# The first attention of a decoder in one stream of quads, with the feed-forward mean taken from statistics

## The chip, the cores and the metric

The kernel runs on one core of one Trainium2 chip. The metric is the device time of one execution in microseconds (us), the median of the runs shown. The engines are named as in the profile: PE is TensorE's matmul and PEld its weight load, DVE VectorE, ACT ScalarE, POOL GpSimd, SP SyncE, whose queue issues most DMAs.

## What is computed

The reference is a decoder with four layers of three sublayers each, on x of 4 batches (B) x 256 tokens (S) x 256 channels, in float32. Each sublayer ends with a residual sum and a layer norm. Two sublayers matter here.

The first is a causal self-attention with 16 heads of 16 channels. Per batch and head: `softmax(q kT)` over the keys at or before each query, times v; then the heads side by side go through an output projection with bias. The scores are large, so the exponential is computed precisely: with y the distance of a score from its row's maximum, y is rounded to whole steps, and exp(y) is exp(rounded part) times exp(rest). The rounded part gets a constant shift, which cancels in the division by the row's sum.

The third is a feed-forward layer with quantised weights and activations: `gelu(x_q w1 + b1)`, a layer norm of each token's 1024 hidden values (which needs their mean and variance), a rounding to 8 bits, and a product with w2.

## The kernel before

**Layout.** The 1024 tokens are 8 tiles (NT) of 128 rows (P); `x_tok` holds them by token, `x_T` by channel (two halves of 128, DC). Each sublayer is a `run()` of a few blocks. A block holds one program per engine; all engines meet in a barrier at its start and end. Within a block the order on each engine is written out by hand, and engines wait for each other's semaphore counts. Weights alternate between two arenas; the next sublayer's are loaded during the present one.

**The start block** (`start`, L3645) has SP issue the three inputs, wait for POOL's constants, issue the first sublayer's weights (`L0Attention.load`, L551) and wait for the inputs. POOL first zeroes the padded weights (L547 to L549). Query weights go in groups of four heads, each head padded from 16 to 32 rows; `load` fetches group 0 by `group_load` (L538), two DMAs of 64-byte pieces.

**Keys and values** (`keys_and_values`, block at L698) are summed in three bfloat16 pieces, with DMAs through memory (L663 to L688) and 1536 matmuls (L763). At its end DVE and ACT add the biases, and SP puts the keys, head by head, at 32-row places with 16 DMAs (L695), and waits for them to land.

**The attention block** (L800) first transposes v (L830). Then a loop over 4 groups of 4 heads: PE projects the group's queries (L840), ACT (L878) and DVE (L898) add the bias, SP reloads the one buffer of query weights for the next group, and POOL copies the group's keys into a zeroed buffer (L817) in which every head has all 128 rows. Then 16 units (one head of one batch) run through a pipeline:

- PE computes a unit's scores (L226), 128 rows deep, two query tiles, the first of 128 keys, the second of 256.
- DVE masks and takes the negated row maximum in one operation (L580), shifts by it (L586), rounds (`quarter`, L149), subtracts the rounded part (L151). ACT takes two exponentials (L155, L156). DVE multiplies them and sums the rows (L598), and inverts the sum (L264).
- PE transposes the probabilities (L285), ACT copies them (L294), PE multiplies them with v (L332), and DVE scales the result into `attended` (L346).

Between these engines there are two buffers for scores and exponents and three for probabilities. In DVE's order, unit s runs to its subtraction, then unit s-1 is multiplied, then an older unit's values are copied. At a group's end the pipeline runs empty.

`turn_attended` (L496) and `linear_tail` (L451, L449; residual L409) close the sublayer. In the feed-forward, `l0_ffn_hidden` (L1471) has PE multiply (L1480), DVE scale (L1492), ACT take the gelu and sum each row by its accumulator (L1509), and DVE take statistics of each half row (L1499). `QuantisedFfn.leave` (L1333) combines these statistics into mean and variance (L1354) and takes the negated mean from ACT's row sums (L1357).

Of the kernel before, what the change touches and what calls it, by code (L numbers as in the profile page):

```python
# [20 lines left out]
B, S, D = 4, 256, 256  # L21
# [103 lines left out]
class PreciseExp:  # L125
# [11 lines left out]
    SHIFTS = (-6.5, -6.625)  # L137
# [378 lines left out]
class L0Attention:  # L516
# [8 lines left out]
    def __init__(self, core, arena):  # L525
# [3 lines left out]
        self.wq = a.take(DC, self.R * 32)  # L529
# [7 lines left out]

    def group_load(self, core, sp, i):  # L538
        w = core.dram["L0_attn_w_qkv"].rearrange("(c p) (s g r d) -> p c s g r d", p=P, s=3, r=self.R, d=self.HD)
        for c in range(DC):  # L540
            dst = self.wq[:, c, :].rearrange("p (r e) -> p r e", e=32)[:, :, 0:self.HD]
            sp.dma_start(dst, w[:, c, 0, i, :, :]).then_inc(core.group_loaded[self.arena].sem, 16)
# [8 lines left out]
    def load(self, core, sp):  # L551
# [12 lines left out]
        self.group_load(core, sp, 0)  # L564
        core.loaded[self.arena].base += 16 * self.n_loads


    ROWS = (slice(0, P), slice(P, 3 * P))
    TURN_LAG, VALUES_LAG, OUT_LAG = 2, 3, 4

    def exponents(self, dve, attn, precise, base, count, u, mask, exponent, whole):

        dve.wait_ge(attn.scores_ready, base + u + 1)

        dve.wait_ge(attn.probs_ready, base + max(0, u - 1))
        wait_alone(dve, attn.passed)
        s = attn.score_bank[u % 2]
        for qt, row in enumerate(self.ROWS):
            n = attn.n_keys(True, qt)
            last = dve.tensor_tensor_reduce(exponent[:, u % 2, row], s[:, qt * S:qt * S + n], mask(qt),  # L580
                                            -1.0, 3.0e38, ALU.add, ALU.min, attn.neg_max[:, u % 2, qt:qt + 1])
        last.then_inc(attn.max_ready, 1)
        dve.wait_ge(attn.max_ready, base + u + 1)
        for qt, row in enumerate(self.ROWS):
            x = exponent[:, u % 2, row]
            last = dve.tensor_scalar(x, x, attn.neg_max[:, u % 2, qt:qt + 1], precise.LIMIT, ALU.subtract,  # L586
                                     ALU.min)
        last.then_inc(precise.scaled, 1)
        precise.split(dve, count, u, exponent[:, u % 2, :], whole[:, u % 2, :])

    def probabilities(self, dve, attn, precise, base, count, u, exponent, whole):

        dve.wait_ge(precise.powers_ready, count + u + 1)

# [175 lines left out]
    def run(self, core, attn, tail, load_next):  # L770
# [24 lines left out]
        for s in (*ready, *copied):  # L795
            s.base += V_ITEMS + per_body * self.GROUPS
# [2991 lines left out]
```

## Time and profile before

| | us |
|---|---|
| median of 3 runs | 2904.71 (2902.6 to 2912.38) |
| the profiled execution | 2903.05 |
| its span, first to last instruction | 2901.3 |
| PE busy | 2247.9 (77%) |
| DVE busy | 1314.7 (45%) |
| ACT busy | 863.1 (30%) |
| POOL busy | 263.9 (9%) |
| mean granted clock of TensorE | 0.846 |

A row of a timeline gives the start and the length of one instruction, or of several of one kind merged (x3), and in brackets how long its engine had been idle before it and who released it. Matmul ends are modelled, and neighbours overlap, so the distance between starts says more than the length. The granted clock is a share of 2.4 GHz. The stages lie so: start block to 11.8 us, keys and values to 264.5, attention block to 567.5, its tail to 596, the second sublayer to 706, the feed-forward to 805.

### The profile page before, as it was taken

The page shows a single profiled execution, that of the slowest core. Times are in us where ns is not written, and L with a number is a line of the kernel's source. Part 1 is how long each engine was busy: PE and PEld are TensorE (multiplying, and loading weights), DVE is VectorE, ACT ScalarE, POOL GpSimd, SP SyncE. Part 2 cuts the span into 40 slices and gives each one's busy share as a digit, 9 for nine tenths or more (in the row PEclk, how much of TensorE's full clock was granted, in tenths as well). Part 3 has the DMA queues.
Part 4 walks back from the last instruction along what each step waited for, and adds up shares of the span by engine and source line. Part 5 has one row for each costly group of instructions (what it writes and reads, how often), then busy time and mean ns, then how long its engine had stood idle before and what let it go on. Part 6 is the DMA issues. An engine that isn't in the chain of part 4 may idle for free. (4 is left out here: it accounts for less than half of the span.)

```text
span 2901.3 us, 33090 instructions
## 1 busy us (share of the span) xinstructions
PE 2247.9 (77%) x10689; PEld 1416.2 (49%) x10692; DVE 1314.7 (45%) x3611; ACT 863.1 (30%) x1893; POOL 263.9 (9%) x383
## 2 busy tenths in 40 slices
PE   1997777811389998878834969999988999688987
PEld 0333556600256675444522445556675666454444
DVE  2002666688755542555445364455612121325542
ACT  0001333331533331444334214455402222313431
POOL 0001000032010001111010100000001111110000
PEclk9999555555689998898967878899898999889998
DMA  4211000011010000100010101000001110100000
GB/s 111 53 53 28 2 1 0 1 38 42 1 30 11 11 0 31 30 15 15 7 23 8 44 1 44 11 0 11 0 1 40 33 33 16 9 17 1 1 1 15
DMA packets 99441, 57.13 MB, mean 20 GB/s; under 512 B 64826, under 2 KB 94345, under 8 KB 99018
## 3 DMA queue, kind: packets, MB, share of 16 engines
q1 hardware_dynamic: 83954, 51.71, 6.5%
q10 hardware_dynamic: 15384, 4.13, 0.7%
q8 instruction: 54, 0.88, 0.1%
q14 instruction: 49, 0.40, 0.0%
HBM read 51.95 MB, written 2.82 MB: 19 GB/s over the span
## 5 line engine op out<-in xcount | busy, mean ns | idle before, releaser
L226 PE MATMUL banks<-work 128*128 128x256 f32 (+2 forms) x1040 | 326.4, 452 | 75.2 <-POOL work L2586 37.7
L226 PEld LDWEIGHTS banks<-work 128*128 128x128 f32 (+1 forms) x1040 | 214.3, 242 | 117.4 <-issue 63.9
L304 PE MATMUL banks<-probs_T,work 128*128 128x256 f32 (+1 forms) x768 | 201.0, 388 | 11.3 <-DVE work L340 11.2
L285 PE MATMUL banks<-ident,probs 128*128 128x128 f32 x972 | 185.2, 318 | 16.8 <-DVE probs L598 13.3
L3161 PE MATMUL banks<-weights_even,x_T 128*128 128x384 f32 x512 | 177.1, 491 | 9.9 <-PEq L3077 9.9
L256 ACT ACTIVATE probs<-masked_scores,neg_max 128x256 f32<-128x256 f32 (+1 forms) x264 | 131.4, 498 | 145.6 <-DVE neg_max L243 145.0
L285 PEld LDWEIGHTS banks<-ident,probs 128*128 128x128 f32 x972 | 141.0, 172 | 64.9 <-DVE probs L273 19.6
L294 ACT ACTIVATE probs_T<-banks 128x512 f32<-128x512 f32 (+1 forms) x260 | 144.4, 556 | 61.2 <-PE banks L285 61.1
L427 POOL TENSOR_SCALAR norm_rstd<-norm_moments 128x1 f32<-128x1 f32 x96 | 24.4, 254 | 1415.1 <-DVE norm_moments L416 1414.9
L304 PEld LDWEIGHTS banks<-probs_T,work 128*128 128x128 f32 (+1 forms) x768 | 119.8, 173 | 64.6 <-issue 35.4
L436 ACT ACTIVATE x_T<-banks 128x256 f32<-128x256 f32 x96 | 36.9, 384 | 383.0 <-PE banks L393 381.7
L451 PE MATMUL banks<-weights_odd,work 128*128 128x256 f32 (+1 forms) x656 | 146.8, 383 | 3.9 <-PEq L3534 1.1
L763 PE MATMUL banks<-work 9*128 9x512 bf16 x1024 | 137.1, 628 | 0.0
L451 PEld LDWEIGHTS banks<-weights_odd,work 128*128 128x128 f32 (+1 forms) x656 | 124.5, 192 | 22.4 <-issue 5.2
L3231 DVE TENSOR_TENSOR work<-work,banks 128x384 f32<-128x384 f32 x64 | 35.5, 554 | 214.0 <-POOL work L3213 199.1
L273 DVE TENSOR_SCALAR probs<-probs,inv_sum 128x256 f32<-128x256 f32 x392 | 126.0, 364 | 7.0
L332 PEld LDWEIGHTS banks<-work,probs_T 128*128 128x128 f32 x384 | 86.8, 326 | 83.0 <-issue 83.0
L763 PE MATMUL banks<-work,weights_odd 9*128 9x512 bf16 x512 | 82.2, 627 | 57.6 <-DMA work<-value_weight_pieces 46.3
L332 PE MATMUL banks<-work,probs_T 128*128 x384 | 92.6, 375 | 44.0 <-ACT probs_T L294 31.6
L3161 PEld LDWEIGHTS banks<-weights_even,x_T 128*128 128x128 f32 x512 | 93.8, 192 | 63.2 <-issue 11.9
L409 DVE TENSOR_TENSOR x_tok<-banks,x_tok 128x256 f32<-128x256 f32 x64 | 27.1, 423 | 205.3 <-PE banks L451 200.5
L393 PE MATMUL banks<-ident,x_tok 128*128 128x128 f32 x192 | 52.2, 368 | 70.5 <-DVE x_tok L420 67.0
(426 smaller groups left out, 3894.5 us busy)
## 6 DMA issues: line engine op xcount, KB each, us to landing
work<-input_pieces SPq DMA_DIRECT2D x144, 48.0 KB
weights_even<-in_L_ffn_w_gate SPq DMA_DIRECT2D x16, 192.0 KB, 2.6
weights_even<-in_L_ffn_w_up SPq DMA_DIRECT2D x16, 192.0 KB, 3.5
weights_even<-in_L_ffn_w_down SPq DMA_DIRECT2D x8, 384.0 KB, 4.3
weights_even<-in_L_ffn_w SPq DMA_DIRECT2D x2, 1024.0 KB
weights_odd<-in_L_attn_Wo SPq DMA_DIRECT2D x1, 2048.0 KB
weights_odd<-in_L_attn_Wq SPq DMA_DIRECT2D x8, 256.0 KB
weights_even<-in_L_xattn_W_o SPq DMA_DIRECT2D x8, 256.0 KB, 2.8
```

The source lines that it names most:

```text
L226: mm = pe.matmul(out[:, qt, 0:n], q[:, qt * P:(qt + 1) * P], k[:, 0:n], start=(i == 0), stop=(i == len(parts) - 1))
L256: last = act.activation(self.probs[:, u % self.PROBS, qt, 0:n], src, ACT.Exp, bias=self.neg_max[:, u % 2, qt:qt + 1], scale=-1.0 if masked ...
L273: last = dve.tensor_scalar(p, p, self.inv_sum[:, u % 8, qt:qt + 1], None, ALU.mult)
L285: mm = pe.transpose(self.turn_bank[u % 2][:, at:at + P], self.probs[:, u % self.PROBS, qt, kt * P:(kt + 1) * P], self.ident[:, :])
L294: act.activation(self.probs_T[:, u % 3, 0:n], self.turn_bank[u % 2][:, 0:n], ACT.Copy).then_inc(self.turn_copied, 1)
L304: mm = pe.matmul(self.value_bank[u % 2][rows, 0:S], w, self.probs_T[:, u % 3, kt * S:(kt + 1) * S], start=(kt == 0), stop=(kt == QT - 1))
L332: mm = pe.matmul(self.value_bank[u % 2][:, qt * n:(qt + 1) * n], self.probs_T[:, u % 3, at:at + P], v(kt), start=(kt == kts[0]), stop=(kt ...
L393: mm = pe.transpose(self.turn_bank[t % 2][:, c * P:(c + 1) * P], self.core.x_tok[:, t, c * P:(c + 1) * P], self.core.ident[:, :])
L436: act.activation(self.core.x_T[:, :, t * P:(t + 1) * P], self.turn_bank[t % 2][:, 0:D].rearrange("p (c t) -> p c t", c=DC), ACT.Copy).then ...
L451: mm = pe.matmul(out, a[:, t * P:(t + 1) * P], w, start=(i == 0 and bias is None), stop=(i == len(rhs_tiles) - 1))
L763: mm = pe.matmul(bank[2 * n + kv][:, :], weights[rows, :], spread_x[rows, i % 2, m, :], start=False, stop=(e == self.IN_TURN - 1))
L3161: mm = pe.matmul(bank[2 * n + s % 2][:, 0:self.W], core.x_T[:, c, t * P:(t + 1) * P], self.w_in[k][:, c, n, :], start=(c == 0), stop=(c == ...
```

## The change

**Loading.** All four groups of query weights are loaded in the start block, 8 DMAs in place of 2, into a buffer of four times the size, which POOL zeroes; `group_load` is gone. SP no longer waits for the placed keys in the block of keys and values; PE does so in the attention block.

**One stream.** The loop over groups is gone. All queries are projected first, then v is transposed into a zeroed `placed` buffer with 32 columns a head. Then 64 units run in one written-out stream, head by head within a batch. Scores are computed for two heads at a time on their own 32 rows of the array, without the keys' copy. Exponents and scores have four slots. The subtraction is POOL's. DVE's order in iteration s is maximum and shift of unit s, multiply of s-2, quarter of s. Values are computed for four heads (a quad) at a time, each into its own 32 columns of the array, giving channels by tokens; ACT copies them, PE turns them back, and DVE normalises a quad in one operation.

**Elsewhere.** The gelu has no accumulator, and the negated mean is taken from the statistics' moments. The second constant shift is -6.375 for -6.625; the second half of the channels comes first in the query projection and the output projection.

The diff, cut:

```diff
-    SHIFTS = (-6.5, -6.625)
+    SHIFTS = (-6.5, -6.375)
...
-        self.group_load(core, sp, 0)
+        for i in range(self.GROUPS):
+            for c in range(DC):
+                dst = self.wq[:, i, c, :].rearrange("p (r e) -> p r e", e=32)[:, :, 0:self.HD]
+                sp.dma_start(dst, w[:, c, 0, i, :, :]).then_inc(core.group_loaded[self.arena].sem, 16)
...
-                sp.wait_ge(placed, 16 * self.H)
...
+    SLOTS = 4
+    TURN_LAG, VALUES_LAG, OUT_LAG = 3, 8, 11
...
+            def _(pool):
+                pool.memset(placed, 0.0).then_inc(cleared, 1)
+                for u in range(UNITS):
+                    pool.wait_ge(quarters, u + 1)
+                    x = exponent[:, u % SLOTS, :]
+                    pool.tensor_tensor(x, x, whole[:, u % SLOTS, :], ALU.subtract).then_inc(rests, 1)
...
+                def scores(pair):
+                    for u in (2 * pair, 2 * pair + 1):
+                        if u >= SLOTS:
+                            pe.wait_ge(maxed, u - SLOTS + 1)
+                    for qt in range(QT):
+                        for u in (2 * pair, 2 * pair + 1):
...
+                            rows = slice(32 * r, 32 * r + 32)
+                            mm = pe.matmul(bank[u % SLOTS][:, qt * S:qt * S + n],
+                                           q_T[rows, i, b * S + qt * P:b * S + (qt + 1) * P],
+                                           keys_T[rows, i, b * S:b * S + n], start=True, stop=True)
...
+                def values(q):
+                    pe.wait_ge(turn_copied, self.R * (q + 1))
...
+                    for kt in range(QT):
+                        for r in range(self.R):
+                            u = self.R * q + r
+                            mm = pe.matmul(raw_bank[32 * r:32 * r + 32, kt * P:S],
+                                           placed[:, b * QT + kt, i * self.R + r, :],
+                                           probs_T[:, u % 8, kt * S:min((kt + 1) * S, 3 * P)],
+                                           start=(kt == 0), stop=(kt == QT - 1), skip_group_check=True)
...
+                scores(0)
+                for s in range(UNITS + self.OUT_LAG):
+                    if s % 2 == 0 and s + 2 < UNITS:
+                        scores(s // 2 + 1)
+                    if 0 <= s - self.TURN_LAG < UNITS:
+                        turn(s - self.TURN_LAG)
+                    q, rest = divmod(s - self.VALUES_LAG, self.R)
+                    if rest == 0 and 0 <= q < QUADS:
+                        values(q)
+                    if rest == 1 and 0 <= q < QUADS:
+                        turn_back(q)
...
+                for s in range(UNITS + self.OUT_LAG):
+                    if s < UNITS:
+                        powers(s)
+                    if 0 <= s - 2 < UNITS:
+                        copy_turned(s - 2)
+                    q, rest = divmod(s - self.VALUES_LAG + 1, self.R)
+                    if rest == 0 and 0 <= q < QUADS:
+                        copy_raw(q)
...
+                for s in range(UNITS + self.OUT_LAG + 1):
+                    if s < UNITS:
+                        row_max(s)
+                        shift(s)
+                    if 0 <= s - 2 < UNITS:
+                        multiply(s - 2)
+                    if s < UNITS:
+                        quarter(s)
+                    q, rest = divmod(s - 6, self.R)
+                    if rest == 0 and 0 <= q < QUADS:
+                        invert(q)
+                    q, rest = divmod(s - self.OUT_LAG, self.R)
+                    if rest == 0 and 0 <= q < QUADS:
+                        normalise(q)
...
-                    dve.tensor_scalar(factor, self.h_sum, -1.0 / self.F, None, ALU.mult).then_inc(d.sem, 1)
+                    dve.tensor_scalar(factor, moments[:, :, 0], -1.0, None, ALU.mult).then_inc(d.sem, 1)
...
-                    act.activation(hidden[:, t, :], hidden[:, t, :], ACT.Gelu,
-                                   accum_out=self.h_sum[:, t:t + 1]).then_inc(a.sem, 1)
+                    act.activation(hidden[:, t, :], hidden[:, t, :], ACT.Gelu).then_inc(a.sem, 1)
```

## Rows read from the trace of the kernel before

**Rows 1.** Busy time of two windows; columns: stretch, length, engines' busy us, granted clock.

```profile
264.50:567.50 303.00, 238.88 (x880) 181.83 (x880) 205.67 (x902) 94.75 (x198) 21.34 (x17) 0.56 0.01 1
...
264.50:279.70 15.20, 10.37 (x36) 6.34 (x36) 6.65 (x22) 3.26 (x6) 7.64 (x5) 1.00 0.05 4
```

**Rows 2.** Timeline, start block and what follows; columns: start, length, engine, line, instruction.

```profile
9.50 1.61 SPq L542 DMA_DIRECT2D weights_even<-in_L_attn_w_qkv  x2
11.81 1.23 DVE L658 CAST weights_even<-x_T 128x2048 bf16<-128x2048 f32 x1 [7.86 <-PEq L3645]
...
74.76 0.61 PE L763 MATMUL banks<-work,weights_odd 9*128 9x512 bf16 x4 [46.29 <-DMA work<-value_weight_pieces]
```

**Rows 3.** Timeline, hand-over to the attention block, its prologue, one group boundary.

```profile
252.24 10.07 SPq L695 DMA_DIRECT2D weights_even<-work  x16
264.52 3.51 POOL L810 MEMSET work<- 128x4096 f32 x1 [237.59 <-POOLq L698]
264.71 3.91 PE L830 MATMUL banks<-ident,work 128*128 128x128 f32 x16 [13.56 <-PEq L698]
...
268.41 4.17 PE L840 MATMUL banks<-x_T,weights_even 128*128 128x512 f32 x8
273.75 0.48 PE L226 MATMUL banks<-work 128*128 128x128 f32 x2 [1.16 <-issue]
...
342.20 6.54 PE L840 MATMUL banks<-x_T,weights_even 128*128 128x512 f32 x8
```

**Rows 4.** Timeline of DVE and ACT, one unit and the next one's start.

```profile
303.00 0.29 DVE L580 CUSTOM_DVE_ANT_0 work<-banks,causal 128x128 f32<-128x128 f32 x1 [0.98 <-PE banks L226]
...
303.68 0.55 DVE L586 TENSOR_SCALAR work<-work,neg_max 128x128 f32<-128x128 f32 x2
304.27 0.36 DVE L149 TENSOR_SCALAR work<-work 128x384 f32<-128x384 f32 x1
304.66 0.56 DVE L151 TENSOR_TENSOR work<-work 128x384 f32<-128x384 f32 x1
305.14 0.28 DVE L598 SCALAR_TENSOR_TENSOR probs<-work 128x128 f32<-128x128 f32 x1
305.26 0.52 ACT L155 ACTIVATE work<-work 128x384 f32<-128x384 f32 x1 [2.76 <-DVE work L151]
...
305.81 0.17 DVE L264 RECIPROCAL inv_sum<-row_sum 128x2 f32<-128x2 f32 x1
306.03 0.19 DVE L346 TENSOR_TENSOR work<-banks,inv_sum 128x32 f32 x1
306.19 0.47 ACT L294 ACTIVATE probs_T<-banks 128x384 f32<-128x384 f32 x1
306.33 0.29 DVE L580 CUSTOM_DVE_ANT_0 work<-banks,causal 128x128 f32<-128x128 f32 x1
```

**Rows 5.** Timeline of POOL and DVE while POOL copies keys.

```profile
328.99 3.38 POOL L817 COPY work<-weights_even 32x1024 f32 x3 [56.35 <-PE banks L226]
...
329.25 0.42 DVE L580 CUSTOM_DVE_ANT_0 work<-banks,causal 128x256 f32<-128x256 f32 x1
...
330.40 1.08 DVE L149 TENSOR_SCALAR work<-work 128x384 f32<-128x384 f32 x1
```

**Rows 6.** Timeline of DVE and POOL in the experts' sublayer.

```profile
2195.15 0.55 DVE L3231 TENSOR_TENSOR work<-work,banks 128x384 f32<-128x384 f32 x1 [8.57 <-POOL work L3213]
...
2195.38 0.83 POOL L3213 TENSOR_TENSOR work<-work 128x384 f32<-128x384 f32 x1 [0.35 <-ACT work L3194]
```

**Rows 7.** Timeline of PE: transposes of the block, tiled matmuls of the linear attention.

```profile
303.93 0.88 PE L285 MATMUL banks<-ident,probs 128*128 128x128 f32 x3
...
1657.58 5.35 PE L2914 MATMUL banks<-work 32*128 32x256 f32 x48 [1.83 <-PEq L2766]
...
1662.86 2.79 PE L2929 MATMUL banks<-work 128*32 128x256 f32 x32
```

**Rows 8.** Timeline of ACT in the feed-forward's gelu loop.

```profile
751.43 1.06 ACT L1509 ACTIVATE work<-work 128x1024 f32<-128x1024 f32 x1 [1.35 <-DVE work L1492]
```

More of the change, by code:

```diff
@@ L565, in load @@
         core.loaded[self.arena].base += 16 * self.n_loads
+        core.group_loaded[self.arena].base += 16 * DC * self.GROUPS
     ROWS = (slice(0, P), slice(P, 3 * P))
[L569 to L589, printed above, removed]
@@ new lines, in turn @@
+                def turn(u):
+                    pe.wait_ge(multiplied, u + 1)
+                    if u >= 2:
+                        pe.wait_ge(turn_copied, u - 1)
+                    for kt, qt in attn.blocks(True):
+                        at = attn.block(True, kt, qt) * P
+                        mm = pe.transpose(bank[4 + u % 2][:, at:at + P],
+                                          probs[:, u % attn.PROBS, qt, kt * P:(kt + 1) * P], core.ident[:, :])
+                    mm.then_inc(turned, 1)
@@ new lines, in shift, with quarter @@
+                def shift(u):
+                    dve.wait_ge(maxed, u + 1)
+                    for qt, row in enumerate(self.ROWS):
+                        x = exponent[:, u % SLOTS, row]
+                        last = dve.tensor_scalar(x, x, attn.neg_max[:, u % 2, qt:qt + 1], LIMIT, ALU.subtract,
+                                                 ALU.min)
+                    last.then_inc(shifted, 1)
+                def quarter(u):
+                    dve.wait_ge(shifted, u + 1)
+                    dve.tensor_scalar(whole[:, u % SLOTS, :], exponent[:, u % SLOTS, :], ROUND, ROUND, ALU.add,
+                                      ALU.subtract).then_inc(quarters, 1)
@@ new lines, in multiply @@
+                def multiply(u):
+                    dve.wait_ge(powered, u + 1)
+                    if u >= attn.PROBS:
+                        dve.wait_ge(turned, u - attn.PROBS + 1)
+                    q, r = divmod(u, self.R)
+                    for qt, row in enumerate(self.ROWS):
+                        n = attn.n_keys(True, qt)
+                        last = dve.scalar_tensor_tensor(probs[:, u % attn.PROBS, qt, 0:n],
+                                                        exponent[:, u % SLOTS, row], 1.0, whole[:, u % SLOTS, row],
+                                                        ALU.mult, ALU.mult, accum_out=row_sum[:, q % 2, qt, r:r + 1])
+                    last.then_inc(multiplied, 1)
@@ L1466, in run @@
         self.stats = work.take(NT, 2, 6)
-        self.h_sum = work.take(NT)
         d = Steps(core.step, scaled=NT, b2=1)
```

240 lines of the change are left out of this document (123 added, 117 removed).

## The prediction

> **What bounds the kernel now.** The change touches two of twelve sublayers, so I first cut the span into stages with the windows of busy time. The main block of the first attention takes 303.00 us of 2901.3 [rows 1]: DVE is busy 205.67 us of it, PE 238.88, ACT 94.75, POOL 21.34, at a granted clock of 0.56. No engine is full, so the order of time decides. In the timeline of one unit (one head of one batch; 64 of them) the starts on DVE are 0.68 (row maximum), 0.59 (shift), 0.39 (quarter), 0.48 (subtraction), 0.67 (multiply), 0.22 (reciprocal) and 0.30 us apart (values, with the gap before the next unit): 3.33 us [rows 4]. Each group of 16 also pays for filling, draining, a new projection and a placing of keys: the projection at 268.41 recurs as the one at 342.20, so 16 units take 73.8 us, or 4.6 each [rows 3], 1.3 more than the unit's own DVE work. So the block is bound by DVE plus hand-offs within a group, and by three drained pipelines between groups. PE is half-clocked: 0.50 or 0.56 means that it spends most of the block at 1.2 GHz.
>
> **The prologue of the kernel.** Six more weight DMAs are issued by SP in the start block, which ends in a barrier. The two of now take 1.61 us, and DVE's first cast starts at 11.81 behind that barrier [rows 2]; the chain from there to the first matmul of the key/value sum at 74.76 is DVE, DMA, DMA, with nothing for the delay to hide behind. In the quiet of 273.7 such an issue takes 0.4 to 0.5 us. Six at 0.45 are 2.7, six at 0.8 are 4.8; zeroing three times more of the query weights on POOL, at 3.51 us per 4096 columns [rows 3], is 768 columns or 0.66 us ahead of them. Bounds +2.9 and +8 (if the queue, still full of the 3 MB of inputs, holds each issue back as long as 1.2 us); I take +4.0.
>
> **The hand-over.** SP no longer waits for the 16 key DMAs to land: their issue ends at 252.24 + 10.07 = 262.31, while POOL's first work of the next block is at 264.52 [rows 3]. The new wait is on PE, behind 20 us of projections, so it costs nothing. -2.0. If PE reached it early it would cost these 2 us again.
>
> **The block's own prologue.** Before: 264.5 to 273.75, 9.25 us to the first score, most of it POOL's memset and four copies of keys. After: all 8 projections at once, 32 matmul records. Eight took 4.17 us at the full clock (granted 1.00 until 279.7, [rows 1]) and 6.54 in the drained boundary [rows 3]: 32 x 0.52 = 16.7, upper bound 32 x 0.82 = 26. Then 16 transposes, 3.9, a last copy 0.7, a wait 0.2: 21.5. The same memset (now of the placed values) runs beside the projections. +12.2 (to +22 cold).
>
> **Removed with the groups.** 293.75 us lie between the first score at 273.75 and the block's end at 567.5. All 64 units, three boundaries with their projections, key placings and weight reloads, and the last drain are in that number, so I replace it whole.
>
> **The new period.** Per unit DVE keeps maximum 0.68, shift 0.59, quarter 0.39 and multiply 0.67: 2.33. Per four units it has one reciprocal (0.22) and one normalisation (some 0.35, between 0.19 for 32 columns and 0.42 for 256): 0.14 a unit. The gap of 0.11 before the maximum (306.03 + 0.19 to 306.33) stays: 2.58. Against this, an operation that doesn't read its predecessor's result starts 0.08 before the record's end (304.66 + 0.56, next at 305.14), a dependent one 0.03 after it (304.27 + 0.36, next at 304.66) [rows 4]. The new order puts multiply of the unit two back between shift and quarter, so two or three junctions gain 0.11: 2.25 to 2.36.
>
> The subtraction goes to POOL. A 128x384 tensor-tensor takes 0.83 us there [rows 6]. Which DVE work can run beside it? While POOL's copies ran, the row maximum (scores from PSUM, mask from SBUF) kept its 0.42 us, but the quarter step took 1.08 instead of 0.36 [rows 4, 5]: operations on SBUF alone and POOL exclude each other. And a DVE tensor-tensor with one operand in PSUM ran 0.55 us across the start of a POOL tensor-tensor that still took 0.83 [rows 6]. So POOL starts 0.08 behind the quarter's end, beside the row maximum of the next unit, and ends 1.27 us after the quarter's start. The shift is due at 0.98 to 1.15. It is held for 0.1 to 0.2. Bounds of the whole period: 2.2 (no hold) and 3.1 (POOL's 0.83 stands wholly in DVE's time). I take 2.40, near the sum.
>
> The GPSIMD Engine Reference of the Trainium skill, section "Engine selection", speaks against this move: an elementwise operation with two inputs belongs on VectorE, as GpSimd is about twice as slow. The rows agree on the price, 0.83 against a step of 0.48. By that rule the subtraction stays on DVE and the period would be 2.30 + 0.48 = 2.78 without any hold, 24 us more over 64 units than my 2.40; I side with the overlap.
>
> Do the others fit in 2.40? PE at half clock: 48 records of the row-tiled 32-row scores took 5.35 us and 32 of the column-tiled 32-column values 2.79 in a later sublayer [rows 7]; here 8 records serve two units (0.45 a unit) and 16 serve four (0.35). Three transposes are 0.88 [rows 7], turning back two more per four units 0.15. Sum 1.83. The old values step alone was six records behind 128-wide weight loads. ACT: both exponentials 0.93 from start to start (305.26 to 306.19) [rows 4], the copy 0.47, a quarter of another: 1.5. Latency: quarter to multiply is 0.36 + 0.08 + 0.83 + 0.1 + 1.03 = 2.4 us and has nearly two periods, because four slots stand where two stood. Score banks: 4, claimed two units ahead. What is late next, should DVE be cut, is PE.
>
> **Sum.** First score to first maximum 1.2; 64 x 2.40 = 153.6; two iterations without multiply -1.3; drain (last powers, multiply, transposes, copy, values at 1.4, copy, turn back, normalise, barrier) 8.5: 162.0 against 293.75, so -131.75. Total 4.0 - 2.0 + 12.2 - 131.75 = -117.5. The profiled execution took 2903.05 around its span of 2901.3; the median of the three times is 2904.71. Profiled: 2785.5; median: 2787.
>
> **The rest.** Feed-forward: removing the accumulator shortens each gelu by the 0.19 us of its read-out, but ACT waits 1.35 us for DVE before each [rows 8]; the mean comes from moments that DVE computes anyway, with the same small operation. 0 (bounds -0.2 and +0.1). If DVE weren't full there, up to 8 x 0.19. Other shifts and the order of halves in two accumulations change values, not instructions: 0. The later layers see nothing new; the next tail at a colder clock could cost up to 2.
>
> **Rivals.** *POOL in DVE's way.* If POOL's tensor-tensor starts late, or blocks the masked maximum too (its mask is in SBUF), its 0.83 comes wholly into the period: 3.13, 64 x 0.73 = +47, 2834. For it: 1.08 for 0.36 in [rows 5]. Against: the unhindered 0.42 and 0.55. The Trainium skill, SBUF — State Buffer, section "SBUF: two separate sides", calls this an exclusive lock taken by whoever starts first and excepts DVE operations with just one SBUF input, which is the reading I follow. *PE becomes the bound.* If the tiled matmuls ran one after another at the 0.82 us per 512 columns of [rows 3], scores would be 2 x 0.20 + 2 x 0.41 = 1.23, values (8 x 0.41 + 8 x 0.20)/4 = 1.22, turns 0.88, turning back 0.15, gaps 0.3: 3.8, 64 x 1.4 = +90, 2877. Against: [rows 7]. *No overlap at all (slower side).* If the four slots don't decouple the chain, because POOL, ACT and DVE each wait for the last one's result in turn, a unit takes its latency: 0.68 + 0.59 + 0.36 + 0.08 + 0.83 + 0.1 + 1.03 + 0.1 + 0.67 = 4.4 to 4.5, +131, 2918. It decides from a period of 4.24 on, where the gain is gone. Today ACT waits for the subtraction before every exponential, for 2.8 us here [rows 4], so the chain is real; against it, the old loop already ran DVE's row maximum ahead of the last multiply.
>
> **Numbers.** Forecast 0.68 (own range 2765 to 2812: period 2.2 to 2.7, start +2.9 to +8, cold projections); POOL in the way 0.17; PE 0.08; no overlap 0.03; something I miss 0.04, faster or in between. The range 2765 to 2835 takes in the second case's centre and leaves out about 0.17. What differs by under 0.3% (8.7 us) can't be told from no change: faster 0.96, same 0.01, slower 0.03.
>
> **What would show it.** Row maxima 2.3 to 2.5 us apart, DVE over 90% busy between them; POOL's subtraction 0.83 to 0.9 each, ending with the start of the second half of the shift; shift's first half about 0.4 instead of 0.28; PE waiting for DVE in every unit; first score 21 to 22 us behind the block's start; DVE's first cast near 15.8; the gelu loop still 2.5 us a tile. Wrong would be: PE or ACT as the releaser of row maxima, POOL records over 1.2, or a first cast after 20.

## The result and the profile after

The changed kernel takes 2764.71 us (median of 3 runs, 2763.35 to 2769.82) against 2904.71: a ratio of 0.9516, 95% interval 0.9483 to 0.9549. On two more chips the same pair gave 0.9515 (0.9493 to 0.9536) and 0.9528 (0.9506 to 0.9550). Forecast were 2787 and a range from 2765 to 2835. So it came out faster still than the range allowed: 22 us under the forecast and just under the low end. The direction was right. Several terms of the sum were mis-sized, all in one direction, and one step, that the later layers see nothing new, was false.

The windows of the changed kernel: up to the attention block, and the block with its drain (window, its length, busy time and count per engine, granted clock, DMA share, GB/s).

```profile
0.00:264.80 264.80, 178.94 (x1552) 65.55 (x1552) 19.14 (x20) 3.70 (x5) 6.30 (x18) 1.00 0.26 67
264.80:436.60 171.80, 143.63 (x784) 80.10 (x784) 147.84 (x742) 99.83 (x214) 67.30 (x65) 0.64 0.01 1
```

303.0 us of block became 171.8 [rows 1]; DVE is busy for 86% of it, where it was 68%. PE is still at a granted clock of 0.64, so mostly at the low level of 1.2 GHz. The start of the kernel and of the block, in its timeline (start, length, engine and line, and in brackets the idle time before and its releaser):

```profile
9.43 6.10 SPq L562 DMA_DIRECT2D weights_even<-in_L_attn_w_qkv  x8
16.02 1.23 DVE L623 CAST weights_even<-x_T 128x2048 bf16<-128x2048 f32 x1 [11.42 <-PEq L3730]
76.21 0.61 PE L727 MATMUL banks<-work,weights_odd 9*128 9x512 bf16 x4 [46.20 <-DMA work<-value_weight_pieces]
...
264.83 3.51 POOL L779 MEMSET work<- 128x4096 f32 x1 [233.68 <-POOLq L663]
265.02 1.19 PE L794 MATMUL banks<-x_T,weights_even 128*128 128x512 f32 x1 [12.00 <-PEq L663]
...
281.71 1.91 PE L803 MATMUL banks<-ident,work 128*128 128x128 f32 x16
...
284.61 0.95 PE L820 MATMUL banks<-weights_even,work 32*128 32x128 f32 x16 [0.99 <-DVE work L929]
285.73 0.29 DVE L939 CUSTOM_DVE_ANT_0 work<-banks,causal 128x128 f32<-128x128 f32 x1 [1.38 <-PE banks L820]
```

The eight issues take 6.10 us where two took 1.61 [rows 2], and the first cast is 4.2 later, as forecast. But the first matmul of the key/value sum is only 1.45 us later than the 74.76 of [rows 2]. The prologue lasts 19.8 us to the first score (284.61).

One unit of the loop in the changed kernel's timeline, from the quarter step before it to its own:

```profile
360.75 0.35 DVE L955 TENSOR_SCALAR work<-work 128x384 f32<-128x384 f32 x1
...
361.02 0.28 DVE L939 CUSTOM_DVE_ANT_0 work<-banks,causal 128x128 f32<-128x128 f32 x1
361.17 0.99 POOL L783 TENSOR_TENSOR work<-work 128x384 f32<-128x384 f32 x1 [1.25 <-DVE work L955]
...
361.23 0.41 DVE L939 CUSTOM_DVE_ANT_0 work<-banks,causal 128x256 f32<-128x256 f32 x1
...
361.68 0.83 DVE L949 TENSOR_SCALAR work<-work,neg_max 128x128 f32<-128x128 f32 x2
362.20 0.52 ACT L891 ACTIVATE work<-work 128x384 f32<-128x384 f32 x1 [0.84 <-POOL work L783]
362.43 0.28 DVE L966 SCALAR_TENSOR_TENSOR probs<-work 128x128 f32<-128x128 f32 x1
...
362.64 0.41 DVE L966 SCALAR_TENSOR_TENSOR probs<-work 128x256 f32<-128x256 f32 x1
...
362.99 0.35 DVE L955 TENSOR_SCALAR work<-work 128x384 f32<-128x384 f32 x1
```

Quarter to quarter is 2.24 us, the mean over all 64 units too ((428.18 - 286.99) / 63). No DVE row carries a bracket: DVE waits for no semaphore. POOL ends at 362.16, 0.99 after its start. The shift's first half starts at 361.68, takes 0.57 where it takes 0.28 without POOL (run 7 has it so), and ends 0.08 behind POOL's end (the row shows both halves as one of 0.83). The waits of the changed kernel between 320 and 400 us (who waits for whom: us in total, times, longest) say the same:

```profile
POOL work L783 <- DVE work L955: 45.0, 36, 1.3
ACT work L891 <- POOL work L783: 27.0, 36, 0.8
PEld banks L832 <- DVE probs L966: 21.9, 30, 1.9
```

POOL, ACT and PE all wait, in the end for DVE, and DVE itself is held once a unit by POOL.

### The profile page after: what moved, and what is told of

Same layout as the page of the kernel before. It is cut to its first block and busy times, and to the rows that moved or that the text cites. A ratio compares the mean times of both kernels' runs of the same rounds, so it can differ in the third digit from the quotient of the medians.

```text
span 2762.8 us, 32044 instructions
## 1 busy us (share of the span) xinstructions
PE 2139.8 (77%) x10593; PEld 1308.6 (47%) x10596; DVE 1254.7 (45%) x3451; ACT 866.4 (31%) x1901; POOL 310.4 (11%) x431
## 5 line engine op out<-in xcount | busy, mean ns | idle before, releaser
L226 PE MATMUL banks<-work 128*128 128x256 f32 (+1 forms) x784 | 234.4, 432 | 69.5 <-POOL work L2671 37.8
L226 PEld LDWEIGHTS banks<-work 128*128 128x128 f32 (+1 forms) x784 | 154.4, 217 | 105.5 <-issue 55.8
L285 PE MATMUL banks<-ident,probs 128*128 128x128 f32 x780 | 127.2, 288 | 4.0 <-DVE probs L273 3.2
L294 ACT ACTIVATE probs_T<-banks 128x512 f32<-128x512 f32 (+1 forms) x196 | 114.0, 582 | 39.1 <-PE banks L285 39.1
L285 PEld LDWEIGHTS banks<-ident,probs 128*128 128x128 f32 x780 | 96.6, 147 | 49.5 <-issue 19.1
L340 DVE COPY work<-banks 128x256 f32 (+1 forms) x192 | 80.5, 419 | 42.6 <-PE banks L304 41.8
```

The lines of the kernel that those rows point to most:

```text
L226: mm = pe.matmul(out[:, qt, 0:n], q[:, qt * P:(qt + 1) * P], k[:, 0:n], start=(i == 0), stop=(i == len(parts) - 1))
L285: mm = pe.transpose(self.turn_bank[u % 2][:, at:at + P], self.probs[:, u % self.PROBS, qt, kt * P:(kt + 1) * P], self.ident[:, :])
L294: act.activation(self.probs_T[:, u % 3, 0:n], self.turn_bank[u % 2][:, 0:n], ACT.Copy).then_inc(self.turn_copied, 1)
L340: dve.tensor_copy(out, self.value_bank[u % 2][rows, 0:S]).then_inc(self.values_copied, 1)
```

## The experiments

Each stands beside the kernel before on its own chip; ratios are given where they decide. "Later part" is the time from the attention's end (the first transpose of the turning behind it, 567.55 and 436.63 in the two profiles) to the last instruction.

**1. The feed-forward mean alone, in the kernel before.**

```
-  dve.tensor_scalar(factor, self.h_sum, -1.0 / self.F, None, ALU.mult)
+  dve.tensor_scalar(factor, moments[:, :, 0], -1.0, None, ALU.mult)
-  act.activation(..., ACT.Gelu, accum_out=self.h_sum[:, t:t + 1])
+  act.activation(..., ACT.Gelu)
```

> The kernel before with the feed-forward mean from statistics alone, so beside 2904.7. Theory: each of the eight gelus is 0.19 us shorter, but ACT waits 1.35 us for DVE before each of them [rows 8], so 0 (between -0.2 and +0.1). Rival: DVE isn't what ACT waits for, and 8 x 0.19 = 1.5 us go. Second rival: the part of the gain that lies behind the feed-forward in the later layers (7.6 us between the block's end and the kernel's end) comes from this edit; then it would show here as -7.

0.9995 (0.9981 to 1.0010). That rules out the second rival's -7, but an interval of some 4 us either way can't tell 0 from -1.5. The profiles can: from the first of the eight gelus to the last it is 16.72 us in the kernel before (734.71 to 751.43) and 16.73 here (735.61 to 752.34). Nothing, as forecast.

**2 and 3. What POOL's subtraction costs: put on DVE, and left out.**

```
+def subtract(u):
+    dve.wait_ge(quarters, u + 1)
+    x = exponent[:, u % SLOTS, :]
+    dve.tensor_tensor(x, x, whole[:, u % SLOTS, :], ALU.subtract).then_inc(rests, 1)
...
 quarter(s)
+subtract(s)
```

POOL's loop is gone in both. In run 3, ACT waits for `quarters` where it waited for `rests`, and the exponentials work on other numbers.

> The changed kernel with the subtraction on DVE, behind the quarter step, and POOL idle. Theory (POOL's subtraction holds DVE's shift by 0.28 of the period of 2.25, and a subtraction on DVE costs 0.48 from start to start): period 2.25 - 0.28 + 0.48 = 2.45, 64 x 0.20 = +13, 2778. Rival 1 (junctions, not POOL, make the shift 0.84 long, so nothing is given back): 2.73, +31, 2796. Rival 2 (the period of 2.25 is PE's at 1.2 GHz, and DVE has slack of some 0.1 to 0.2): +0 to +6, and DVE would wait for PE in the changed kernel.

> The changed kernel without the subtraction of the rounded part (the exponentials then work on other numbers; ACT waits for the quarter step instead of POOL). Theory (lock): the shift falls from 0.84 to 0.55, the period from 2.25 to 1.97, 64 x 0.28 = -18, 2747. Rival (PE comes next): scores 1.65 / 2 + turns 0.90 + values 1.51 / 4 + turning back 0.64 / 4 = 2.26 at 1.2 GHz, so the period stays at 2.25 and only the idle time changes its place: 0, 2765. Between them, if PE's clock rises with the closer work: period 2.0 to 2.15, -6 to -16.

On DVE: 2794.85, ratio 0.9609 (0.9583 to 0.9634), 30 us above the changed kernel, of which the loop has 23 (63 x 0.37); the mean period is 2.61. Without it: 2754.19, ratio 0.9472 (0.9450 to 0.9494); the mean period is 2.02. Two units without the subtraction, DVE alone, the first with a quad's normalisation:

```profile
358.14 0.36 DVE L951 TENSOR_SCALAR work<-work 128x384 f32<-128x384 f32 x1
358.41 0.29 DVE L977 TENSOR_TENSOR work<-banks,work 128x128 f32<-128x128 f32 x1
...
359.28 0.55 DVE L945 TENSOR_SCALAR work<-work,neg_max 128x128 f32<-128x128 f32 x2
...
360.31 0.35 DVE L951 TENSOR_SCALAR work<-work 128x384 f32<-128x384 f32 x1
360.58 0.28 DVE L935 CUSTOM_DVE_ANT_0 work<-banks,causal 128x128 f32<-128x128 f32 x1
...
361.25 0.55 DVE L945 TENSOR_SCALAR work<-work,neg_max 128x128 f32<-128x128 f32 x2
361.72 0.28 DVE L962 SCALAR_TENSOR_TENSOR probs<-work 128x128 f32<-128x128 f32 x1
...
362.27 0.35 DVE L951 TENSOR_SCALAR work<-work 128x384 f32<-128x384 f32 x1
```

The shift is 0.55 long again. The plain unit takes 1.96, the one with the normalisation 2.17, and the mean of all is 2.02, which is DVE's own work in place of the 2.25 to 2.36 that I had summed. The start-to-start times are 0.27 (quarter), 0.67 (maximum), 0.47 (shift), 0.55 (multiply): all but one junction start some 0.08 before the record in front ends.

In the changed kernel the unit with the normalisation is as short as the plain one:

```profile
356.25 0.35 DVE L955 TENSOR_SCALAR work<-work 128x384 f32<-128x384 f32 x1
356.52 0.28 DVE L981 TENSOR_TENSOR work<-banks,work 128x128 f32<-128x128 f32 x1
...
356.68 1.00 POOL L783 TENSOR_TENSOR work<-work 128x384 f32<-128x384 f32 x1 [1.25 <-DVE work L955]
...
357.38 0.64 DVE L949 TENSOR_SCALAR work<-work,neg_max 128x128 f32<-128x128 f32 x2
...
358.50 0.35 DVE L955 TENSOR_SCALAR work<-work 128x384 f32<-128x384 f32 x1
```

The shift comes 0.20 later and its pair takes 0.64 instead of 0.83, so it still ends with POOL, and the unit takes 2.25. POOL thus stands on the loop's chain: 0.42 from the quarter step's start to POOL's, 0.99 of POOL, 0.83 from its end to the next quarter step. It costs 0.28 in a plain unit, but only 0.23 on the average of all (2.24 against 2.02), as the hold swallows the normalisation and the reciprocal.

Of the 18 us expected, the loop gave 14 (63 x 0.23) and the median 10.5; in its profile the key/value sum began 5.8 us late. PE as the bound is refuted: it followed to 2.02, at a granted clock of 0.63 between 290 and 420 us, where the changed kernel has 0.59. With the subtraction on DVE:

```profile
362.62 0.36 DVE L951 TENSOR_SCALAR work<-work 128x384 f32<-128x384 f32 x1
363.01 0.56 DVE L957 TENSOR_TENSOR work<-work 128x384 f32<-128x384 f32 x1
363.49 0.28 DVE L935 CUSTOM_DVE_ANT_0 work<-banks,causal 128x128 f32<-128x128 f32 x1
```

It costs its 0.48 and makes the junction ahead of it a dependent one (0.39 instead of 0.27), which my 2.45 had left out; the rest of the 0.16 by which it was short is the hold, taken off at 0.28 and not at its mean of 0.23.

By the Trainium skill, GPSIMD Engine Reference, section "Engine selection", a two-input elementwise operation belongs on VectorE, because GpSimd takes about twice as long. The trace agrees on the durations (0.99 against 0.56), but following the rule here costs 23 us in the loop: what counts is what POOL takes away from the engine that bounds, 0.23 a unit, against the 0.59 that the operation costs there (2.61 against 2.02).

**4 and 6. The six query-weight loads of groups 1 to 3 issued behind the spreading of the inputs.**

```
                     spread_inputs(sp, i)
+                self.load_groups(core, sp, range(1, self.GROUPS))
                 load_next(sp)
```

> The changed kernel with the six query-weight loads of groups 1 to 3 issued by SP behind the last spreading of the inputs instead of in the start block. Theory: the first cast on DVE comes back from 16.02 to 11.8, but the transfers behind it absorb 2.3 us of it, so the first matmul of the key/value sum goes from 76.2 to 74.8 and the end of the sum by 1.9: -1.4 to -1.9, 2763. Rival 1 (nothing absorbs it, 4.2 on the path): -4.2, 2760.5. Rival 2: the memset of the longer weights and not the six issues holds the start, 0.

> The changed kernel with the six weight loads behind the spreading of the inputs, once more, beside the changed kernel on the same chip. Theory (start cost 4.2, as the first cast moves from 16.0 to 12.1, and the transfers behind it absorb none of it on average): -4, so 2761 to 2763 where the changed kernel has 2766. Rival (transfers absorb it): -1 to 0.

2764.69 (0.9518) the first time and 2764.94 (0.9502) the second, beside 2768.75 (0.9515) for the changed kernel on the second chip. The first cast is back at 12.1 and 12.0. For the key/value sum's first matmul one pair of profiles is no measure. With the loads in the start block it begins at 75.6 to 82.0 us (11 profiles, mean 77.8), without them at 71.7 to 77.8 (9 profiles, mean 73.9): 3.9 us on the average, give or take 1.7, near the forecast's +4.0. So nothing steady absorbs 2.3 of it, as I had expected in run 4 from the first pair. The medians can tell 0 to -4, no more.

**5. The changed kernel again.**

> The changed kernel once more, unaltered, as the one that the other runs of this chip stand beside. Theory of the execution (what the later layers gave back, 7.6 us between the attention's end and the kernel's end, and the start's 1.5 us instead of 4.2 are differences between single executions): the profile shows other values of both, the start at +1.5 to +7 (first matmul of the key/value sum at 76 to 82), the later part at 2326 to 2340 us. Rival (both belong to the change): again 76.2 and 2326 within 0.5. The median: 2765 to 2768 either way.

2768.75, ratio 0.9515. The sum begins at 77.4, the later part is 2328.5: the start moves with the execution (77.4 for 76.2), the later part stays low. Each theory was half right.

**7. The multiplication ahead of the shift.**

```
 row_max(s)          # two conditions on s are left out here
-shift(s)
 if 0 <= s - 2 < UNITS:
     multiply(s - 2)
+shift(s)
 quarter(s)
```

> The changed kernel with the multiplication of the unit two back ahead of the shift instead of behind it, so that it, with two operands in SBUF, follows the row maximum beside which POOL subtracts. Theory (POOL holds whatever DVE operation on SBUF alone stands there, 0.28): the multiplication's first half takes 0.56 instead of 0.28, and the quarter step now follows the shift whose result it needs, +0.10: period 2.24 + 0.10 = 2.34, 64 x 0.10 = +6. Rival (the lock holds only the shift, a copy-like operation with one operand, and the multiplication runs beside POOL): period 2.24 - 0.28 + 0.10 = 2.06, -11. If the powers come too late for the multiplication (2.5 us after the quarter's start, with 3.0 to have): a longer gap ahead of it, up to +0.2 a unit.

2782.42, ratio 0.9562 (0.9542 to 0.9581); period 2.43. Its timeline:

```profile
361.26 1.00 POOL L783 TENSOR_TENSOR work<-work 128x384 f32<-128x384 f32 x1 [1.44 <-DVE work L955]
...
361.38 0.42 DVE L939 CUSTOM_DVE_ANT_0 work<-banks,causal 128x256 f32<-128x256 f32 x1
...
361.72 0.68 DVE L966 SCALAR_TENSOR_TENSOR probs<-work 128x128 f32<-128x128 f32 x1
...
362.34 0.41 DVE L966 SCALAR_TENSOR_TENSOR probs<-work 128x256 f32<-128x256 f32 x1
```

Now the multiplication is held, by 0.40 (0.68 for 0.28), longer than the shift was: it starts 0.46 behind POOL's start instead of 0.51, and ends 0.15 behind POOL's end instead of 0.08. The theory of a lock was right, its size short by half: of the 0.19 that the period grew, the new junction ahead of the quarter step is the 0.10 expected, and 0.07 is that the held operation lets go later. Both operations are held until POOL ends (362.26 here), while the row maximum, with its scores in PSUM, is not.

The Trainium skill, SBUF — State Buffer, section "SBUF: two separate sides", says so of a VectorE operation with two SBUF inputs against a GpSimd one that reads SBUF, and of one in a two-port performance mode. The first case shows in this run. The shift has one SBUF input and is held too, so the exception that I had made for every such operation was too wide; that the shift runs in a two-port mode is not shown by a run, but the quarter step, also with one input, takes 0.35 for the shape for which the subtraction takes 0.56.

**8. The multiplication one unit back instead of two.**

```
-    multiply(s - 2)
+    multiply(s - 1)
```

> The changed kernel with the multiplication of the unit one back instead of two, so that quarter step (0.43 to POOL's start), POOL (0.99), a signal (0.1), both powers (0.98) and the multiplication (0.61) must follow each other within one unit. Theory (two units of distance are what hides the chain): period 3.1 to 3.2, 64 x 0.9 = +58, 2823. Rival (engines wait little for each other and DVE's own 1.97 a unit decides): 2.24, 0.

2819.21, ratio 0.9692 (0.9673 to 0.9712), 50 us above the changed kernel; period 3.09. DVE now waits (its waits between 320 and 400 us):

```profile
DVE probs L966 <- ACT work L892: 19.6, 26, 0.8
```

The chain is real and as long as expected; the two units of distance hide it. This was the mechanism of the slower-side rival. How many slots that distance needs was not tried.

**9 and 10. Idle time between the attention and the later layers, 136.0 and 13.8 us of it.**

```
+with nc.Block("l0_idle") as block:
+    @block.gpsimd
+    def _(pool):
+        for n in range(50):        # 5 in the other
+            pool.wait_ge(idle, n)
+            pool.memset(probs_T, 0.0).then_inc(idle, 1)
 turn_attended(core, "l0_attention_turn", attended, attended_T)
```

> The changed kernel with 50 memsets of 128x3072 on POOL, one after another (some 2.65 us each, 130 to 136 in all), between the attention's end and the turning behind it, so that the later layers start when they do in the kernel before. What is asked is why the later part (from the attention's end to the kernel's end) is shorter by some 9 us on the average of the runs than before. Theory 1 (place in time: the granted clock steps at fixed moments of the execution, and the layers meet them elsewhere): the later part goes back to 2338, the median to 2766 + 133 + 9 = 2908. Theory 2 (what the attention did to the clock before its end): between, and the first stages behind the idle time differ. Theory 3 (the change itself, whatever the place): later part 2329, the median 2899.

> The same with 5 memsets, 13.3 us. If the layers' place in time decides, the later part moves by some us either way of 2329, so the median lies more than 3 us from 2766 + 13.5 = 2779.5; if it doesn't, within 3 us of it.

2906.69 (median of 12 runs) and 2786.98. The changed kernel has a mean of 2766.0 over 13 runs, so a mere shift would give 2902.0 and 2779.8: 4.7 and 7.2 more were measured (each give or take some 3.5). In the single profiled executions the later parts are 2329.1 and 2331.4, still those of the new loop. But the medians stand for many executions, and by them most of the 7 us by which the changed kernel's later layers are faster is gone again, be the idle time 14 us or 136. Neither theory of run 9 stands cleanly: with 136 us of idle time in place of 133 the first gives 2911 and the third 2902, and 2906.69 lies halfway. By run 10's own measure, 3 us, the layers' place in time, or the idle time as such, matters.

**11. Scores unit by unit.**

```
-for qt in range(QT):
-    for u in (2 * pair, 2 * pair + 1):
+for u in (2 * pair, 2 * pair + 1):
+    for qt in range(QT):
```

> The changed kernel with the scores of a pair issued unit by unit instead of query tile by query tile, so that neighbouring matmuls of the order no longer lie in two row groups. Theory (PE waits for DVE in every unit and has 0.3 us a unit left): 0, 2766, period 2.24. Rival (they ran beside each other and that kept PE out of the bound): 1.65 a pair becomes 1.9 to 2.5, PE 2.4 to 2.7 a unit at 1.2 GHz, +10 to +27.

2767.61, ratio 0.9529, period 2.24: no effect. PE has slack enough to hide it, whichever way the matmuls ran.

**13 to 16. Where the later layers' gain comes from.** In order: the kernel before with 14.5 us of idle time; the kernel before with every edit but the loop; the changed kernel with the old order of halves in the tail; the kernel before.

> The kernel before with four memsets of 128x4096 on POOL (3.51 us each, 14 to 17 in all) between the attention's end and the turning behind it. Theory 1 (the clock's pattern that the attention's last units hand over runs on into the later layers): the idle time cuts it off, the later part falls from 2334-2340 to 2329, L1's latent layer begins 320 us behind L1's attention instead of 324 to 327, and the median is 2907 + 15 - 8 = 2914. Theory 2 (it lies in the old loop as a whole, or in what the executions draw by chance): 2334 to 2340, the median 2922.

> The kernel before with every edit outside the attention's loop: mean from statistics, shift -6.375, the second channel half first in the tail. Theory 1 and 2 of the hand-over: the later part stays at 2334 to 2340, median 2907. Rival (one of these edits moves the waits of the later layers): the later part falls to 2329, median 2899.

> The changed kernel with the tail's first channel half first, as before. Hand-over theories: 2767, later part 2326 to 2332. Rival (the order of halves): later part 2334 to 2340, median 2775.

> The kernel before, unaltered, for a third profile: ratio 1.000, later part 2334 to 2340 and 324 to 327 us from L1's attention to its latent layer, if the difference belongs to the kernel; 2326 to 2332 and 320, if two executions drew it by chance.

2917.76 (1.0042, 1.0026 to 1.0058), 2906.62 (1.0002, 0.9987 to 1.0017), 2766.83 (0.9528) and 2903.86 (0.9988, 0.9971 to 1.0004). The idle time behind the old loop costs 13, no more than its own 14.5.

| kernels | later part, us | L1 attention, us | L2 cross attention, us |
|---|---|---|---|
| old loop: before, 16, 1, 14 | 2333.8, 2339.8, 2340.2, 2340.3 | 323.8, 325.7, 327.5, 324.0 | 438.8, 440.7, 439.2, 440.6 |
| old loop with idle time: 13 | 2339.5 | 322.6 | 439.2 |
| changed: after, 5, 17; and 15 | 2326.1, 2328.5, 2322.5; 2328.5 | 320.2, 320.0, 320.0; 319.9 | 434.3, 434.1, 434.3; 435.7 |
| with idle time: 9; 10 | 2329.1; 2331.4 | 319.2; 319.6 | 434.2; 439.1 |
| subtraction on DVE: 2 | 2338.9 | 320.3 | 440.6 |
| other new loops: 3, 4, 6, 7, 8, 11, 12, 18 | 2324.4 to 2332.1 | 319.7 to 320.0 | 434.0 to 438.1 |

(L1 and L2 are the second and third layer. The sublayers' lengths are from the first thing that DVE does for one, a semaphore event included, to that for the next.) The old loop is followed by 2334 to 2340 us in five profiles, the new one by 2322 to 2332 in 14 of 15. Every profile with the new loop has 319 to 320 us in L1's attention, none with the old one does. The instructions there are the same; the granted clock isn't. The same stretch of that sublayer, 398 to 405 us behind the attention's end, in the kernel before and then the changed one (minimum, median and maximum duration in ns, and the stretch's window with the granted clock):

```profile
L285 PE MATMUL banks<-ident,probs x8: 421/421/476, 966.9 to 970.2; 128*128 128x128 f32 x8
...
965.50:972.50 7.00, 6.00 (x19) 4.69 (x19) 4.67 (x10) 3.15 (x12) 2.74 (x2) 0.52 0.00 0
```

```profile
L285 PE MATMUL banks<-ident,probs x12: 272/273/328, 836.0 to 841.6; 128*128 128x128 f32 x12
...
834.60:841.60 7.00, 5.03 (x28) 4.15 (x29) 5.75 (x14) 4.64 (x17) 3.18 (x2) 1.00 0.01 3
```

The granted clock is 0.52 in the first, nearly all of it the low level (1.2 GHz), and 1.00, the high one, in the second. The whole sublayer, in the windows of the kernel before, of the changed one, and of run 9:

```profile
806.50:1130.30 323.80, 295.23 (x1329) 219.18 (x1329) 159.19 (x401) 105.04 (x332) 19.00 (x25) 0.96 0.04 12
```

```profile
678.10:998.30 320.20, 291.29 (x1328) 216.20 (x1329) 157.21 (x400) 104.97 (x332) 18.87 (x24) 0.97 0.04 12
```

```profile
811.10:1130.30 319.20, 289.11 (x1328) 214.95 (x1328) 157.33 (x400) 104.97 (x332) 18.85 (x24) 0.98 0.04 12
```

PE is busy 4 to 6 us less for the same matmuls. Run 9 has this sublayer within 5 us of where the kernel before has it and still takes 319.2, so the place in time is not the cause in this sublayer. The edits outside the loop aren't (14, 15), and neither is what PE did just ahead of the hand-over (13). L2's cross attention doesn't divide so cleanly: behind the new loop it takes 434.0 to 439.1, and 440.6 in run 2, and one and the same kernel had 435.6 and 438.1 in its two profiles (12, 18). Whether its place in time matters there is not shown: with 13.8 us of idle time it took 439.1, with 136.0 us 434.2.

**12, 17 and 18. A faster version.** Late loads, and the second half of the query projections inside the loop:

```
-Q_ITEMS = [(i, half) for i in range(self.GROUPS) for half in range(2)]
+Q_ITEMS = [(i, 0) for i in range(self.GROUPS)]
...
+if s < self.GROUPS:
+    project_late(s)        # half 1 of group s, into bank 6 + s % 2, copied by ACT
```

> A version meant to be the fastest: the changed kernel with the six weight loads late (as in the run on that) and only the projections of the first half of the tokens ahead of the loop; the other four run in the loop's first four units on the two banks that the values need only from the eighth on, copied by ACT. Theory (16 of 32 matmuls of 0.53 leave the prologue; in the loop PE has no turns until the third unit and no values until the eighth, so they cost nothing there): -8.4 on the -3 of the late loads: 2755. Rival (in the loop they run at half clock, 0.8 each, ahead of the scores of the next pair): row maxima of the first four units wait, 3 to 5 us come back, 2759.

> The changed kernel, unaltered, beside the next one: 2767, attention's end at 436 to 439 (later if the key/value sum starts later), later part 2326 to 2330, 320 us from L1's attention to its latent layer as in every profile with the new loop.

> The version with late loads and late half of the queries again. Theory (its gain of 3 to 4 in the start and 8 in the prologue reaches the end; the last median was high by chance): 2755 to 2758, 10 below the changed kernel. Rival (the later layers take most of it back through the granted clock): 4 to 5 below, 2762, with the later part in the profile 2331 or more.

Run 12: 2762.91, beside the 2767.61 of run 11. Side by side: 2754.45 (0.9492, 0.9468 to 0.9516) against 2763.60 (0.9528, 0.9506 to 0.9550), 9 us below. The attention ends at 425.8 and 426.3 instead of 435.5 to 438.3: side by side 7.3 less in the prologue, 2.6 ahead of it, and 0.8 given back in the loop. Nearly all of it reaches the end in this pair. In the first pair it was 4.7, with runs of run 12 between 2755.9 and 2772.7.

## Why the prediction missed

By its own steps, in the profile of each kernel. The forecast of the profiled time was -117.5; measured were -138.3 (2764.71 against 2903.05), or -138.5 in the span, which the steps add up to.

| step | forecast | measured |
|---|---|---|
| start and hand-over (the block's start) | +2.0 | +0.3 |
| the block's prologue (to the first score) | +12.2 | +10.6 |
| first score to the attention's end | -131.75 | -141.8 |
| later layers | 0 | -7.6 |

**Start and hand-over.** The forecast was +4.0 and -2.0. The first was right in size: 4.2 at the cast, and 3.9 at the sum on the average of the profiles. That 1.45 showed here is the spread between executions, which one profile hides. My step missed that this spread, some 6 us, is larger than the term. The sum itself took 0.4 longer, and the hand-over gave -1.6.

**Prologue.** The 32 projections took 16.85 us, forecast 16.7, but that was luck. The changed kernel's timeline, and the window of its first part:

```profile
265.02 5.46 PE L794 MATMUL banks<-x_T,weights_even 128*128 128x512 f32 x6 [12.00 <-PEq L663]
...
270.28 11.60 PE L794 MATMUL banks<-x_T,weights_even 128*128 128x512 f32 x26
...
265.00:270.00 5.00, 4.97 (x6) 2.18 (x7) 0.00 (x0) 0.69 (x1) 3.35 (x1) 1.00 0.02 5
```

The first six start 0.88 us apart on the average, nearly all others 0.43. My 0.52 was the mean of eight in [rows 3] of which only the first was slow. So the six ran at half the rate of the others, which is the low level (1.2 GHz), behind 12.0 us in which PE had no work. The granted clock reads 1.00 there only because its record has no entry ahead of 270.8 us in this trace (269.5 in the kernel before); the 1.00 of [rows 1], on which I had relied, stands on the same gap. The 16 transposes took 1.9 instead of 3.9: the 3.91 of [rows 3] stand right behind 13.56 us without work for PE and start 0.21 apart, low level too, with two waits for copies; here they follow the projections and start 0.11 apart. I had carried a price over without asking what PE did ahead of it.

**The loop, the largest error.** 64 units of 2.24 instead of 2.40 are 10 us. Two halves of the step failed in opposite ways. DVE's own work was priced 0.2 to 0.3 too high (2.25 to 2.36 against a mean of 2.02 in run 3). Three junctions gained 0.12 each, the most that "two or three junctions" at 0.11 allowed; beyond that the gap of 0.11 ahead of the maximum went, and reciprocal and normalisation cost some 0.07 a unit in run 3, not 0.14. POOL's hold was priced too low, at 0.1 to 0.2 against 0.23 (0.28 in a plain unit), as its subtraction takes 0.99, not the 0.83 of [rows 6]. What I did not see is that the hold fixes the period: what DVE does between the quarter step and the shift costs nothing as long as it fits in. The rest of the mechanism is as forecast: the maximum runs free, the shift is held until POOL ends, PE and ACT wait.

How the 142 us divide among the changes in the block no run shows. An estimate from [rows 3] and [rows 4]: the groups' 1.3 us a unit over the unit's own work are 83 us, and the unit's 3.33 against 2.24 are 70; the new loop's own start and drain take some of it back.

**The later layers.** "See nothing new" was the false step. The runs show 7 us less on the average of all times (2904.4 over 87 runs and 2766.0 over 13 are 138.4 apart, the attentions' ends 131.0) and 12.8 by the profiles, with the same instructions at another granted clock where I looked. What carries it from the new loop into a sublayer 240 us later is not settled. In L1's attention it is not the place in time, not the edits elsewhere and not PE's last microseconds ahead of the hand-over. But idle time behind the new loop takes 5 to 7 us back by the medians (9, 10), which that sublayer, still at 319 to 320, does not show, so for the other later layers the place in time, or the idle time as such, stays a rival. That the old loop is a loop of the sequencers and the new one is written out, that the buffers lie elsewhere, and that waits on counts have other values, wasn't tried.

**The rivals.** POOL wholly in DVE's way (3.13) is refuted by the period of 2.24 and by run 3, which gives back 0.23 and not 0.83; PE as the bound (3.8) by run 3. The lost overlap exists one unit of distance away (run 8).

**The range.** It was wide upwards, to hold the rivals, and narrow downwards: with the period at its low bound of 2.2 and the start at +2.9 the sum gives 2773, so only 8 us were left below for all else. Four errors of 1.6 to 10 us went the same way. A term called 0 for four fifths of the span needed a width of its own.

## What to carry to other kernels

In a loop that one engine bounds, sum that engine's start-to-start times for the new neighbours, junction by junction: a step that no longer follows the one whose result it reads starts earlier (0.27 instead of 0.39 here), and that can be worth as much as moving an operation: three junctions at 0.12 and the gap of 0.11 are 0.47 a unit, the moved subtraction 0.36 (0.59 less the hold's 0.23). This is read from the timelines; the order was not tried by itself. Move an operation to a slower engine if what it holds up on the bounding one is less than what it costs there, and keep enough units of distance to hide its chain. Once it is there, look whether it fixes the period: then work on the bounding engine inside the hold is free, and cutting it gains nothing. Carry a price over only with what its engine did ahead of it. When a stage is changed, give the untouched rest a width where its granted clock varies: here 0.3% of it moved without an edit.

## What was unexpected of the hardware

- The same 2.3 ms of unchanged work took 2322.5 to 2332.1 us (once 2338.9) behind one form of a stage and 2333.8 to 2340.3 behind another. In L1's attention, 319.2 to 320.3 against 322.6 to 327.5, the granted clock differs and the instructions don't.
- The first six projections behind 12.0 us without work for PE start 0.88 us apart and the rest 0.43, while the granted clock reads 1.00 for both: ahead of its first entry, at 270.8 us, the record shows full clock whatever PE had.
- The loop on DVE, held once a unit by POOL, takes 2.25 us whether or not the unit has a normalisation of 0.20 in it; without POOL the units are 1.96 and 2.17.
- The first matmul behind the DMAs of the key/value sum starts anywhere between 75.6 and 82.0 us in eleven profiles with the same start, the first cast between 15.9 and 16.2 in all.
- POOL's 128x384 subtraction takes 0.99 us here and 0.83 in a later sublayer, at the same shape.
- An operation that POOL holds ends with it, however early it asks: the shift 0.08 behind POOL's end, asked 0.51 or 0.70 us behind its start; the multiplication 0.15 behind, asked at 0.46.
